# The weight split of a cross-interaction kernel moved ahead of unit 0's products, and three of its tiles split instead of taken whole

## The chip, the cores and the metric

The kernel runs on all 8 cores of one Trainium2 chip. The batch of 512 samples is cut into 8 parts of 64, one for each core, and the cores exchange nothing. The metric is the device time in microseconds of the slowest core. Each core has a TensorE (PE, matrix products into PSUM), a VectorE (DVE), a ScalarE (ACT), a GpSimd (POOL) and a SyncE (SP, which here issues most transfers). All of them run their own instruction lists in order and wait for each other through semaphores.

## The reference

Cut to what matters: 32 embedding rows of 64 numbers per sample are looked up, two layers of a compressed interaction network multiply fields in pairs and mix the products with a matrix, and a small network follows on the sums.

```python
e = jnp.stack([tbl_f[ids[:, f]] for f in range(32)], axis=1)     # (512, 32, 64)

def _cin_layer(h, h0, W, b):
    Wr = W.reshape(W.shape[0], h.shape[1], h0.shape[1])
    x = jnp.einsum('bhd,bmd,ohm->bod', h, h0, Wr) + b[None, :, None]
    return jax.nn.relu(x)

x1 = _cin_layer(e, e, W1, b1)                 # 128 outputs from 32 x 32 pairs
direct2 = _cin_layer(x1[:, :64], e, W2, b2)   # 128 outputs from 64 x 32 pairs
z = jnp.sum(jnp.concatenate([x1[:, 64:], direct2], axis=1), axis=-1)
h = jnp.concatenate([z, dense_ctx], axis=1)
h = jnp.maximum(h @ W_top1 + b_top1, 0.0)
h = jnp.maximum(h @ W_top2 + b_top2, 0.0)
y = h @ W_top3
```

## The kernel before

A core works in 8 **units** of 8 samples, each 512 columns wide (8 samples by 64 numbers). The pairs of a layer are laid on the 128 partitions in **tiles**: layer 1 has four tiles (0 to 3) and a smaller one called FAR, layer 2 has sixteen (0 to 15). For each tile DVE multiplies the two factors (`products1` into `feat1`, L409; `products2` into `feat2`, L441, always two tiles per instruction), and TensorE multiplies the tile by its weights and adds it to the unit's sum in PSUM (L759 and L756 for layer 1, `layer2` for layer 2).

A tile of layer 2 is multiplied in one of two ways. **Whole**: float32 weights times float32 products (L774), which the records show as two matmuls. **Split**: both factors are cut into a rounded part and what is left of it. ACT writes the rounded part of the products (`round_part`, L604) and POOL or DVE the rest (`form_rest`, L274 and L449). TensorE then makes three matmuls: part by rounded weights (L780), part by rest of the weights (L781), and rest by rounded weights (L784). The rest is multiplied four tiles later than the part (`REST_LAG`). The list `mults2(unit)` holds this order, and `whole(unit)` says which tiles are whole: 0, 15, 4, 8 and 12 in units 0 to 2, only 0 and 15 from unit 3 on, and before the change also 1, 2 and 3 in unit 0. In units 0 to 2 POOL forms all rests.

The split of the weights themselves happens once. Eleven of the sixteen weight tiles arrive in `w2_raw`, which lies in the buffer of products 12 to 14 (`feat2[:, 12:15]`). ACT rounds them into `w2_part` (L689), DVE subtracts (`split_w2`, L466) into `w2_rest`. Since the raw weights of tiles 1 to 3 are read from that buffer by the whole matmuls of unit 0, `products2(0, 6)` waits for the last of these (L519).

The order of work is written out by hand for each engine. At the start POOL issues 14 gathers (L264, two for each of units 0 to 6; from unit 2 on each pair waits until the gather two units before has landed), and only then begins with the rests of unit 0. Unit 0 gets its shifted copies of the rows from TensorE (`pick_part`, `pick_rest`, L797 and L800) through ACT copies (`copy_roll`, L664); later units get them by transfers on SP's queue. `relu1` (L640) makes a unit's layer-1 result, which L833 and L840 spread over the partitions for unit 0's layer 2. TensorE then runs layer 2 of unit 0 up to tile 7, layer 1 of unit 1, the rest of layer 2 of unit 0, layer 1 of unit 2, and from there unit by unit.

## Time and profile before

| | us |
|---|---|
| median of 3 runs | 157.21 (157.07 to 157.3) |
| the profiled execution, its own time | 157.76 |
| its span, slowest core (core 3) | 155.9 |
| spans of cores 0, 1, 2 | 153.5, 153.7, 152.9 |
| spans of cores 4, 5, 6, 7 | 153.2, 153.4, 152.3, 153.6 |
| TensorE busy on core 3 | 144.4 (93%) |
| DVE, ACT, POOL busy on core 3 | 125.0 (80%), 110.8 (71%), 124.5 (80%) |

Busy time is an average over the whole span. The first fifth of it is a start-up in which TensorE has gaps, the middle is a stretch in which TensorE is busy throughout, and the last few microseconds are a chain of small steps. The records of all eight cores are there, so a stretch can be read on the slowest core and on an ordinary one.

### The profile page before, as it was taken

What the parts mean: (1) busy time and instruction counts of PE and PEld (TensorE: products, weight loads), DVE (VectorE), ACT (ScalarE), POOL (GpSimd) and SP (SyncE); (2) the same over time, 40 slices, a digit from 0 to 9 for tenths busy, and PEclk for the clock granted to TensorE, in tenths of its full rate; (3) what the DMA queues carried; (4) which work ended last, traced back from release to release, by engine and by line L of the source; (5) the groups of instructions that cost most, each with busy time, mean ns of one, the idle gap of its engine ahead of it and who ended that gap; (6) DMA issues with size and microseconds to landing.
All of it is one profiled execution on the core that took longest, in us unless ns stands there. A gap on an engine that the chain in (4) does not pass through costs nothing.

```text
span 155.9 us, 2110 instructions; the slowest of 8 cores (152.3 to 155.9 us)
## 1 busy us (share of the span) xinstructions
PE 144.4 (93%) x512; PEld 93.5 (60%) x512; DVE 125.0 (80%) x135; ACT 110.8 (71%) x320; POOL 124.5 (80%) x102
## 2 busy tenths in 40 slices
PE   6869869499999999999999999999999999999974
PEld 5653523236646664667468756865687568776773
DVE  2179069999998759876999999889979991999751
ACT  3026174565466899589999987998999789889110
POOL 2765727495899499959899999999999999999100
PEclk9999999999999999999999999999999999999999
DMA  3676894739789379989706992878069403000000
GB/s 33 188 200 179 227 245 125 218 110 222 193 234 366 135 205 288 278 267 241 292 4 211 323 246 94 214 192 339 0 191 312 172 8 127 3 0 4 0 0 0
DMA packets 15822, 26.08 MB, mean 167 GB/s; under 512 B 2242, under 2 KB 4418, under 8 KB 15810
## 3 DMA queue, kind: packets, MB, share of 16 engines
q1 hardware_dynamic: 14722, 24.23, 51.7%
q0 software_dynamic: 512, 0.53, 2.7%
q10 hardware_dynamic: 576, 1.19, 2.5%
q8 instruction: 4, 0.07, 0.2%
q14 instruction: 8, 0.07, 0.2%
HBM read 21.87 MB, written 0.92 MB: 146 GB/s over the span
## 4 chain that ended last, share of the span: by engine, by line
PE 71%; DVE 10%; issue 9%; DMA 4%; ACT 3%; POOL 1%; DVEq 0%; ACTq 0%
PE banks L759 14%; PE banks L784 13%; PE banks L780 13%; PE banks L781 13%; PE banks L774 12%; DVE feat L441 4%; DMA gathered<-in_table,idx 3%; DVE feat L409 3%; DMA ids_sb<-in_ids 1%; PE banks L756 1%; PE banks L883 1%; ACT part L604 1%; PE banks L790 1%; ACT banks L645 1%; DVE w_rest L466 1%
## 5 line engine op out<-in xcount | busy, mean ns | idle before, releaser
L274 POOL TENSOR_TENSOR rest<-feat,part 128x512 fp32r<-128x512 f32 x80 | 107.6, 1381 | 9.8 <-ACT part L604 7.6
L441 DVE TENSOR_TENSOR feat<-banks,roll 128x1024 f32<-128x1024 f32 x64 | 75.2, 1214 | 12.4 <-ACT banks L624 7.2
L604 ACT ACTIVATE part<-feat 128x1024 fp32r<-128x1024 f32 (+1 forms) x62 | 55.5, 914 | 13.2 <-DVE feat L441 6.9
L780 PE MATMUL banks<-part,w_part 128*128 128x512 f32 x100 | 45.8, 458 | 2.7 <-ACT part L604 2.7
L784 PE MATMUL banks<-rest,w_part 128*128 128x512 f32 x100 | 39.8, 430 | 0.2 <-DVE rest L449 0.2
L781 PE MATMUL banks<-part,w_rest 128*128 128x512 f32 x100 | 39.5, 395 | 0.0
L645 ACT ACTIVATE banks<-banks,consts_sb 128x64 f32<-128x64 f32 x104 | 30.2, 302 | 0.0
L759 PE MATMUL banks<-feat,w_sb 128*128 128x512 f32 x64 | 29.2, 596 | 0.5 <-DVE feat L409 0.3
L774 PE MATMUL banks<-feat,w_whole 128*128 128x512 f32 x50 | 25.6, 594 | 1.6 <-DVE feat L441 1.6
L780 PEld LDWEIGHTS banks<-part,w_part 128*128 128x128 f32 x100 | 18.8, 188 | 11.2 <-ACT part L604 4.4
L784 PEld LDWEIGHTS banks<-rest,w_part 128*128 128x128 f32 x100 | 18.7, 188 | 8.6 <-issue 2.4
L645 ACT ACTIVATION_READ_ACCUMULATOR banks<-banks,consts_sb 128x1 f32 x104 | 23.3, 224 | 0.0
L781 PEld LDWEIGHTS banks<-part,w_rest 128*128 128x128 f32 x100 | 18.8, 188 | 7.3 <-issue 3.6
L264 POOL DMA_INDIRECT gathered<-in_table,idx x16 | 15.6, 974 | 8.0 <-issue 5.1
L759 PEld LDWEIGHTS banks<-feat,w_sb 128*128 128x128 f32 x64 | 11.9, 189 | 13.9 <-issue 12.1
L409 DVE TENSOR_TENSOR feat<-banks,roll 128x1024 f32<-128x1024 f32 x14 | 17.0, 1215 | 0.5 <-issue 0.5
L449 DVE TENSOR_TENSOR rest<-feat,part 128x512 fp32r<-128x512 f32 x20 | 16.7, 845 | 0.0
L774 PEld LDWEIGHTS banks<-feat,w_whole 128*128 128x128 f32 x50 | 9.4, 189 | 8.0 <-issue 6.7
L640 ACT ACTIVATE x<-banks,consts_sb 128x512 f32<-128x512 f32 x8 | 5.5, 690 | 7.8 <-PE banks L756 7.8
L624 ACT ACTIVATE banks<-xa 128x512 f32<-128x512 f32 x12 | 7.9, 655 | 0.0
L664 ACT ACTIVATE roll<-banks 128x1024 f32<-128x1024 f32 x4 | 4.1, 1024 | 4.3 <-PE banks L800 2.4
L794 PE MATMUL banks<-zeros 128*128 128x256 f32 x20 | 6.0, 466 | 1.2 <-DVE zeros L478 1.2
(63 smaller groups left out, 77.1 us busy)
## 6 DMA issues: line engine op xcount, KB each, us to landing
roll<-rows SPq DMA_DIRECT2D x56, 256.0 KB, 5.3
xa<-x SPq DMA_DIRECT2D x12, 256.0 KB, 2.5
same<-rows SPq DMA_DIRECT2D x7, 256.0 KB, 3.3
x_sides<-rows SPq DMA_DIRECT2D x14, 128.0 KB, 5.1
wt_sb<-in_wt SPq DMA_DIRECT2D x2, 512.0 KB, 6.5
rows<-gathered SPq DMA_DIRECT2D x7, 128.0 KB, 2.3
feat<-in_w ACTq DMA_DIRECT2D x1, 704.0 KB
feat<-in_w1ab SPq DMA_DIRECT2D x1, 512.0 KB
```

Of the source, the lines that this page charges most:

```text
L264: pool.indirect_dma_start(gathered[:, u, n * D:(n + 1) * D], None, table, bass.IndirectOffsetOnAxis(ap=idx[:, u * NG + n:u * NG + n + 1], ...
L274: nc.gpsimd.tensor_tensor(rest[:, k], feat2[:, q], part[:, k].bitcast(F32), ALU.subtract).then_inc(s_rest_pool, 1)
L409: nc.vector.tensor_tensor(feat1[:, tiles], x.unsqueeze(1).to_broadcast([P, GROUP, N]), shifted, ALU.mult).then_inc(s_pair1, 1)
L441: nc.vector.tensor_tensor(feat2[:, tiles], xa_ps[:, i].unsqueeze(1).to_broadcast([P, GROUP, N]), roll[:, u % ROLL_SLOTS, g * GROUP:(g + 1) ...
L449: nc.vector.tensor_tensor(rest[:, k], feat2[:, q], part[:, k].bitcast(F32), ALU.subtract).then_inc(s_rest_dve, 1)
L604: nc.scalar.activation(part[:, first:last + 1], feat2[:, tiles[0]:tiles[-1] + 1], ACT.Copy).then_inc(s_part, len(tiles))
L645: last = nc.scalar.activation(dst[:, cols], src[:, cols], ACT.Relu, bias=bias, accum_out=z[:, u * UB + b:u * UB + b + 1])
L759: nc.tensor.matmul(ps, w1_sb[:, tile], feat1[:, tile], start=start, stop=stop).then_inc(s_mult1, 1)
L774: nc.tensor.matmul(ps, whole_weights(u, q), feat2[:, q], start=start, stop=stop).then_inc(s_mult2, 1)
L780: nc.tensor.matmul(ps, w2_part[:, w], part[:, k], start=start, stop=False)
L781: nc.tensor.matmul(ps, w2_rest[:, w], part[:, k], start=False, stop=stop).then_inc(s_mult2, 1)
L784: nc.tensor.matmul(ps, w2_part[:, w], rest[:, k], start=start, stop=stop).then_inc(s_mult2, 1)
```

## The change

Tiles 1 to 3 of unit 0 are split like other tiles, so `whole` no longer has a case for unit 0, `whole_weights` is gone, ACT gets two more rounding instructions in unit 0 (tile 1; tiles 2 and 3), POOL three more rests there, and TensorE nine matmuls in place of three whole ones. The rounding and the splitting of the weights are cut in two (6 and 5 tiles) and moved ahead: on ACT before `relu1(0)`, on DVE before `products2(0, 0)`. TensorE now waits for both pieces before tile 1. `products2(0, 6)` waits for the split alone. The first pair of layer-1 products of unit 0 is made as two single tiles, and TensorE's layer-1 tile 0 waits for the first of them alone. POOL's late weight split waits for three roundings instead of two.

```diff
-WHOLE_UNIT0 = (1, 2, 3)
+FIRST_SPLIT = 6
 def whole(unit):
-    if unit == 0:
-        return WHOLE_FIRST + WHOLE_UNIT0
     return WHOLE_FIRST if unit < UNITS_FIRST else WHOLE
...
         def made1(unit, n):
-            return unit * (T1 // GROUP) + n + 1
+            return unit * (T1 // GROUP) + n + 2
...
-            def products1(u, n):
-                tiles = slice(n * GROUP, (n + 1) * GROUP)
+            def products1(u, n, tiles=None):
+                tiles = tiles or slice(n * GROUP, (n + 1) * GROUP)
...
-                dve.wait_ge(s_w2_part, 1)
+                dve.wait_ge(s_w2_part, 1 if stop == FIRST_SPLIT else 2)
...
-            products1(0, 0)
+            products1(0, 0, slice(0, 1))
+            products1(0, 0, slice(1, GROUP))
             products1(0, 1)
...
             split_far(0)
+            split_w2(0, FIRST_SPLIT)
+            split_w2(FIRST_SPLIT, T2 - NWF)
             products2(0, 0)
             products2(0, 1)
             products2(0, 2)
-            split_w2(0, T2 - NWF)
...
-            dve.wait_ge(s_w2_rest, 1)
-            dve.wait_ge(s_mult2, mult2(0, "whole", WHOLE_UNIT0[-1]))
+            dve.wait_ge(s_w2_rest, 2)
             products2(0, 6)
...
+            def round_w2(first, stop):
+                nc.scalar.activation(w2_part[:, NWF - NW + first:NWF - NW + stop], w2_raw[:, first:stop],
+                                     ACT.Copy).then_inc(s_w2_part, 1)
...
             round_far(0)
+            act.wait_ge(s_w2, 16)
+            round_w2(0, FIRST_SPLIT)
+            round_w2(FIRST_SPLIT, T2 - NWF)
             relu1(0)
             act.wait_ge(s_picked, 5)
             copy_roll(2, first_roll[:, 0:GROUP])
+            round_part(0, ROUNDS[0])
             act.wait_ge(s_picked, 6)
             copy_roll(3, last_roll)
-            act.wait_ge(s_w2, 16)
-            nc.scalar.activation(w2_part[:, NWF - NW:], w2_raw, ACT.Copy).then_inc(s_w2_part, 1)
+            round_part(0, ROUNDS[1])
...
-                        pe.wait_ge(s_pair1, made1(u, tile // GROUP))
+                        pe.wait_ge(s_pair1, 1 if (u, tile) == (0, 0) else made1(u, tile // GROUP))
...
-            pe.wait_ge(s_w2, 16)
-            layer2(0, mults2(0)[1:step_of(0, 5)])
-            pe.wait_ge(s_w2_rest, 1)
-            layer2(0, mults2(0)[step_of(0, 5):step_of(0, FIRST_TILES)])
+            pe.wait_ge(s_w2_rest, 2)
+            layer2(0, mults2(0)[1:step_of(0, FIRST_TILES)])
             layer1(1, MULT1[:T1])
```

TensorE, from tile 0 of unit 0's layer 2 to layer 1 of unit 1, with the semaphores each waits for. Before: tile 0, tiles 1 to 3 whole, tile 4 whole, tiles 5, 6 and 7 split, then layer 1 (L759).

```order
L774 MATMUL banks<-feat,w_whole 128x512 [waits s_pair2,s_first_roll,s_w2_whole]
L774 MATMUL banks<-feat 128x512 [waits s_pair2,s_w2]
L774 MATMUL banks<-feat 128x512 [waits s_pair2] x2
L774 MATMUL banks<-feat,w_whole 128x512 [waits s_pair2]
L780 MATMUL banks<-part,w_part 128x512 [waits s_part,s_w2_rest]
L781 MATMUL banks<-part,w_rest 128x512
...
L759 MATMUL banks<-feat,w_sb 128x512 [waits s_pair1] x4
```

Now, in the same place: L781 and L782 are part by rounded weights and part by rest of the weights, L785 is the rest of the products, made by POOL (tile 1's behind tile 5, tile 2's behind tile 6, tile 3's behind tile 7), and L765 is layer 1 of unit 1.

```order
L775 MATMUL banks<-feat,w_whole 128x512 [waits s_pair2,s_first_roll,s_w2_whole]
L781 MATMUL banks<-part,w_part 128x512 [waits s_part,s_w2_rest]
L782 MATMUL banks<-part,w_rest 128x512
...
L775 MATMUL banks<-feat,w_whole 128x512 [waits s_pair2]
...
L785 MATMUL banks<-rest,w_part 128x512 [waits s_rest_pool]
...
L765 MATMUL banks<-feat,w_sb 128x512 [waits s_pair1] x4
```

Three matmuls that wait for POOL (L785, one for each of tiles 1 to 3) now stand ahead of layer 1 of unit 1; before there was none.

ACT, from the layer-1 copies of unit 0 to its layer-2 parts. Before, the weights (L689) come after all four copies of the shifted rows:

```order
L664 ACTIVATE roll<-banks 128x1024 [waits s_pair1] x2
L591 ACTIVATE part_x<-feat_x 64x512 [waits s_far]
L640 ACTIVATE x<-banks,consts_sb 128x512 [waits s_mult1]
L664 ACTIVATE roll<-banks 128x1024 [waits s_picked] x2
L689 ACTIVATE w_part<-feat 128x1408 [waits s_w2]
L619 ACTIVATE banks<-same 128x512 [waits s_same1,s_first_roll]
```

Now, where L663 is the weights, L639 is `relu1` and L603 is `round_part`:

```order
L590 ACTIVATE part_x<-feat_x 64x512 [waits s_far]
L663 ACTIVATE w_part<-feat 128x768 [waits s_w2]
L663 ACTIVATE w_part<-feat 128x640
L639 ACTIVATE x<-banks,consts_sb 128x512 [waits s_mult1]
L667 ACTIVATE roll<-banks 128x1024 [waits s_picked]
L603 ACTIVATE part<-feat 128x512 [waits s_pair2]
L667 ACTIVATE roll<-banks 128x1024 [waits s_picked]
L603 ACTIVATE part<-feat 128x1024 [waits s_pair2]
```

The weights moved from behind the copies to ahead of `relu1(0)`, and the parts of tiles 1 to 3 stand between and behind the last two copies.

## Rows read from the trace of the kernel before

**Rows 1.** Cores view, an ordinary and the slowest core: span, mean granted clock

```profile
core 1: 153.7 us, clock 1.000
core 3: 155.9 us, clock 1.000
```

**Rows 2.** Windows, core 1: stretch; busy us (count) of PE, PEld, DVE, ACT, POOL; clock

```profile
105.00:120.00 15.00, 15.00 (x56) 10.24 (x55) 14.11 (x14) 13.71 (x45) 15.00 (x12) 1.00 0.66 174
```

**Rows 3.** Timeline, core 1, TensorE: start us, us, engine, line, what, [idle before <-releaser]

```profile
19.90 1.02 PE L774 MATMUL banks<-feat,w_whole 128*128 128x512 f32 x2
...
23.33 1.02 PE L774 MATMUL banks<-feat,w_whole 128*128 128x512 f32 x2
...
26.17 0.50 PE L780 MATMUL banks<-part,w_part 128*128 128x512 f32 x1 [1.35 <-issue]
...
27.29 1.98 PE L759 MATMUL banks<-feat,w_sb 128*128 128x512 f32 x4
29.55 1.99 PE L759 MATMUL banks<-feat,w_sb 128*128 128x512 f32 x4 [0.28 <-DVE feat L409]
...
32.73 0.39 PE L780 MATMUL banks<-part,w_part 128*128 128x512 f32 x1
...
34.83 1.02 PE L790 MATMUL banks<-x,spread_sb 128*128 128x512 f32 x2
...
40.35 3.59 PE L759 MATMUL banks<-feat,w_sb 128*128 128x512 f32 x8
```

**Rows 4.** Timeline, POOL: core 1 (first two rows), core 5 (last row)

```profile
25.47 0.94 POOL L264 DMA_INDIRECT gathered<-in_table,idx  x1 [0.27 <-issue]
26.44 8.71 POOL L274 TENSOR_TENSOR rest<-feat,part 128x512 fp32r<-128x512 f32 x7
...
25.05 8.71 POOL L274 TENSOR_TENSOR rest<-feat,part 128x512 fp32r<-128x512 f32 x7
```

**Rows 5.** Timeline, core 1: DVE and ACT between layer 1 and layer 2 of unit 0

```profile
15.01 0.74 DVE L388 SCALAR_TENSOR_TENSOR split_x<-part_x,consts_sb,feat_x 64x512 fp32r<-64x512 f32 x1 [0.17 <-issue]
18.31 3.49 DVE L441 TENSOR_TENSOR feat<-banks,roll 128x1024 f32<-128x1024 f32 x3 [2.56 <-PE banks L833]
21.72 1.61 DVE L466 TENSOR_TENSOR w_rest<-feat,w_part 128x1408 fp32r<-128x1408 f32 x1
...
14.36 0.62 ACT L591 ACTIVATE part_x<-feat_x 64x512 fp32r<-64x512 f32 x1
16.41 0.69 ACT L640 ACTIVATE x<-banks,consts_sb 128x512 f32<-128x512 f32 x1 [1.43 <-PE banks L756]
...
19.24 1.02 ACT L664 ACTIVATE roll<-banks 128x1024 f32<-128x1024 f32 x1 [0.88 <-PE banks L800]
20.16 1.37 ACT L689 ACTIVATE w_part<-feat 128x1408 fp32r<-128x1408 f32 x1
```

**Rows 6.** DMA view, core 1, 14.75 to 15.9 us, ACT's queue: packets, MB, share

```profile
q10 hardware_dynamic: 93, 0.18, 40.3%
```

**Rows 7.** Timeline, core 0: a DVE weight split and a POOL gather that met

```profile
21.48 1.61 DVE L466 TENSOR_TENSOR w_rest<-feat,w_part 128x1408 fp32r<-128x1408 f32 x1
...
22.02 1.88 POOL L264 DMA_INDIRECT gathered<-in_table,idx  x1 [1.93 <-DMA gathered<-in_table,idx]
```

**Rows 8.** Timeline, layer 1 of units 3 and 4: core 1 (first two rows), core 3

```profile
56.33 3.59 PE L759 MATMUL banks<-feat,w_sb 128*128 128x512 f32 x8
...
72.89 3.59 PE L759 MATMUL banks<-feat,w_sb 128*128 128x512 f32 x8
...
59.74 3.59 PE L759 MATMUL banks<-feat,w_sb 128*128 128x512 f32 x8
...
75.38 3.59 PE L759 MATMUL banks<-feat,w_sb 128*128 128x512 f32 x8
```

**Rows 9.** Timeline, core 3: DVE's first layer-2 products, and layer 1 of unit 1

```profile
20.82 3.49 DVE L441 TENSOR_TENSOR feat<-banks,roll 128x1024 f32<-128x1024 f32 x3 [5.06 <-issue]
...
30.69 1.98 PE L759 MATMUL banks<-feat,w_sb 128*128 128x512 f32 x4
```

More of the change, by code:

```diff
@@ L295, in _ @@
                             gather(u, n)
-                    pool.wait_ge(s_w2_part, 2)
+                    pool.wait_ge(s_w2_part, 3)
                     nc.gpsimd.tensor_tensor(w2_rest[:, 0:NWF - NW], w2_whole[:, NW:], w2_part[:, 0:NWF - NW].bitcast(F32),
@@ L408, in products1 @@
                     dve.wait_ge(s_mult1, mult1(u - 1, tiles.stop - 1))
-                nc.vector.tensor_tensor(feat1[:, tiles], x.unsqueeze(1).to_broadcast([P, GROUP, N]),
+                nc.vector.tensor_tensor(feat1[:, tiles], x.unsqueeze(1).to_broadcast([P, tiles.stop - tiles.start, N]),
                                         shifted, ALU.mult).then_inc(s_pair1, 1)
@@ L757, in layer1 @@
                     else:
-                        pe.wait_ge(s_pair1, made1(u, tile // GROUP))
+                        pe.wait_ge(s_pair1, 1 if (u, tile) == (0, 0) else made1(u, tile // GROUP))
                         nc.tensor.matmul(ps, w1_sb[:, tile], feat1[:, tile], start=start, stop=stop).then_inc(s_mult1, 1)
-            def whole_weights(u, q):
-                if u == 0 and q in WHOLE_UNIT0:
-                    return w2_raw[:, W2_ORDER.index(q) - NWF]
-                return w2_whole[:, W2_ORDER.index(q)]
             def layer2(u, steps):
@@ L773, in layer2 @@
                         pe.wait_ge(s_pair2, pair2(u, q // GROUP))
-                        nc.tensor.matmul(ps, whole_weights(u, q), feat2[:, q],
+                        nc.tensor.matmul(ps, w2_whole[:, W2_ORDER.index(q)], feat2[:, q],
                                          start=start, stop=stop).then_inc(s_mult2, 1)
```

## The prediction

> **What bounds the kernel now.** I read the cores view first. An ordinary core spans 153.7 us (core 1), and core 3 is 2.2 us longer [rows 1]. The windows view says why a start-up change counts in full: in 105 to 120 us TensorE is busy for 15.00 of 15.00 us at a granted clock of 1.00, and so is POOL [rows 2]. From unit 1 on TensorE works through, so whatever makes its start-up longer or shorter is carried to the end. The timeline then shows the start-up on core 1. TensorE takes tile 0 of unit 0's layer 2 at 19.90 us and ends tiles 0 to 3, all whole, at 23.33. After tiles 4 and 5 it idles for 1.35 us until the part of tile 6 is there at 26.17. Layer 1 of unit 1 begins at 27.29, and layer 1 of unit 2, the last step of the start-up, at 40.35 [rows 3]. POOL issues its last gather at 25.47 and forms seven rests from 26.44 on [rows 4]. In that order nothing waits for these, since the first rest is multiplied only behind tile 9, after layer 1 of unit 1.
>
> What TensorE pays for each kind of tile follows from starts, not from the durations shown: four whole tiles in 3.43 us (19.90 to 23.33) make 0.86 each, and nine matmuls of the split kind in 2.10 us (32.73 to 34.83) make 0.233 each, so 0.70 for a split tile [rows 3].
>
> **The change part by part.** Single tiles in layer 1. DVE makes three pairs in 3.49 us [rows 5], so 1.16 for a pair; two singles cost that and one more fixed part, 0 to 0.2 us, and I take 0.1. TensorE can begin layer 1 earlier, but it gains nothing by it: its last matmul there, FAR, needs `split_x`, which ends on DVE at 15.01 + 0.74 = 15.75, behind all these products, and `relu1` follows at 16.41, released by that matmul [rows 5]. So the result comes 0 to 0.2 us later, 0.1 taken.
>
> Weights ahead on ACT. The rounding took 1.37 us in one piece [rows 5]; two pieces take 1.4 to 1.6. They go into the 1.43 us in which ACT waits between `part_x` (ended 14.98) and `relu1` [rows 5]. That is full to the brim: 0 to 0.2 us late, and `relu1` is already counted 0.1 late. The load must be there at 15.0: from 14.75 us on only 0.18 MB of ACT's queue are still on the way, less than the whole weights (0.32 MB) which that queue issues last [rows 6], so I take it as landed.
>
> Weights ahead on DVE. 1.61 us in one piece, 1.6 to 1.8 in two, inside the 2.56 us for which DVE waits ahead of its first layer-2 products at 18.31 [rows 5]. Hidden, and it takes 1.6 us out of DVE's list behind 21.72: products of tiles 6 and 7 come 1.5 us earlier.
>
> Three tiles split. On TensorE 3 x (0.70 - 0.86) = -0.48 us. On ACT two roundings, about 0.6 and 1.0 us going by the copies of like size [rows 5]. Tile 1's goes between the last two copies, where 0.88 us are idle [rows 5], at 19.7 to 20.2; the copy behind it then ends near 21.2, and tiles 2 and 3 near 22.2. TensorE then goes through tile 0 (to 20.8), tile 1, a wait of 1 us for tile 2, tiles 2 and 3 to 23.2, tile 4, tile 5: at 24.5 it stands at the rest of tile 1.
>
> And there is the cost. The three rests of tiles 1 to 3 are POOL's, ahead of all others, and in TensorE's list they stand ahead of layer 1 of unit 1. POOL is not free before 26.44 and takes 8.71 / 7 = 1.24 us for a rest [rows 4]. So the rest of tile 1 is there at 27.7, of tile 2 at 28.9, of tile 3 at 26.44 + 3.73 = 30.17. With its matmul and the handover (0.35) layer 1 of unit 1 begins at 30.5 instead of 27.29: 3.2 us later. The wait at 24.5 also swallows what the front loses: up to 3 us there cost nothing. Queued behind it on TensorE are layer 1 and the FAR tile of unit 1, and behind these the spread that unit 1's products need.
>
> From there to layer 1 of unit 2 stand, in bare work, 8 half-tiles of layer 1 at 0.43, five steps at 0.86 (tiles 8, 12, 15, two spreads) and 19 split matmuls at 0.233: 3.44 + 4.30 + 4.43 = 12.2 us. Before it took 40.35 - 27.29 = 13.06 [rows 3], with waits for DVE and FAR which DVE's lead now removes. Layer 1 of unit 2 begins at 42.7, 2.35 us later. POOL's later rests keep ahead: the eighth of the eleven is there near 36.4 us, and TensorE wants it no sooner than 40.
>
> After that 0.9 us come back on core 1: between units 3 and 4 it took 72.89 - 56.33 = 16.56 us, while core 3, which came 3.4 us later, took 15.64 [rows 8]. A core that comes later does not meet that stall. Net for core 1: 2.35 - 0.9 = +1.45 us. On core 5 POOL is free at 25.05, 1.4 us sooner than on core 1 [rows 4], so the rise is about 1 us less and there is less to get back: core 1 stays among the slowest.
>
> One more term, from DVE and POOL meeting. On core 0 a gather that usually takes 0.94 us took 1.88: it started at 22.02 during the weight split and ended at 23.90, 0.81 after that split's end at 23.09 [rows 7]. The split now runs at about 15.8 to 17.5, over other gathers. On core 1 that can push POOL's gathers, and so its first rest, back by 0 to 0.9 us; where the old place was hit, as on core 0, it is taken out. I take +0.15, so +1.6 in all.
>
> The Trainium skill has this as a rule: "SBUF — State Buffer", on the shared port pair, says that VectorE with two SBUF inputs and GpSimd hold that pair exclusively and for a whole instruction. Rows 7 agree. By that rule in full a gather met by both pieces would lose their 1.8 us and the time would be 160.4; the trace shows 0.94 lost, so I stay with the smaller term.
>
> **How it stands to the median.** The profiled execution took 157.76 us, 1.8 more than its longest span; the median is 157.21. Core 3 was longest there because its first layer-2 products start at 20.82 after 5.06 us of idle time which no wait explains, and its layer 1 of unit 1 only at 30.69 [rows 9]. Without that stall the execution would be 153.7 + 1.8 = 155.5, below the median. So the timed runs have a slowest core of some 155.4 us, and the trace doesn't tell what holds it. If it is an ordinary start-up, only later or with more stalls, the change adds its 1.6 us: 157.21 + 1.6 = 158.8. That is my forecast, with 157.9 to 159.6 around it (0.7 us for the stall that comes back or doesn't, 0.8 for POOL).
>
> **The rivals.** *Not slower: the stall of core 3 belongs to every run.* Then the slowest core is bound by DVE and ACT in front, not by POOL. In the changed order its delay falls into the wait for the rests: POOL would be free there by about 25 (as on core 5), DVE ends its first products at 22.0, and tiles 6 and 7 come at 28, so layer 1 of unit 1 begins near 29.5 instead of 30.69, and with 0.5 us of TensorE work and the waits saved core 3 ends 1.7 us sooner, at 154.2. The slowest is then core 1 at 153.7 + 1.6 = 155.3: 157.1 us in all. It decides as soon as such a stall is 1.6 us or longer in the timed runs. For it speaks that 157.21 - 1.8 lies that far above every ordinary core, against it that seven of eight cores show no stall.
>
> *The front end is what counts.* If gathers land a good 2 us sooner in the timed runs than in this trace, POOL is free near 24.4 and the rests are no bound. Then TensorE's 0.48 us and part of the 1.35 us wait are gained, about 1 us: 156.2. On cores 1 and 5 the rests begin only at 26.44 and 25.05 [rows 4], so little speaks for it.
>
> *More than forecast.* TensorE's idle stretch ahead of the rest of tile 1 is 3.2 us, more than twice its longest here on core 1 [rows 3]. If the lower clock level (1.2 instead of 2.4 GHz) follows, the next 3 us of matmuls take twice as long, about 1.5 us: 160.3. The same time comes out if both weight pieces hit gathers. The granted clock of core 1 is 1.000 throughout [rows 1]. The Trainium skill, "TensorE: Matmul & The Clock Gate" (HAM oscillation), says that long idle gaps bring TensorE back to the lower clock; no row here shows it in the start-up.
>
> **How the numbers follow.** Forecast (157.9 to 159.6, about 158.8): 0.55, all slower. Stall of core 3 (156.7 to 157.7, about 157.1): 0.28, of which faster 0.09, within 0.2% 0.11, slower 0.08. Front end (156.2): 0.08, of which faster 0.05, same 0.03. More than forecast (160.3): 0.09, slower. A step of 0.2% (0.3 us) is about what a measurement of this kernel can tell from no change. Together: slower 0.72, same 0.14, faster 0.14. The range runs from 156.8 to 159.7: it leaves out the front end's case (most of 0.08), the upper one (0.09) and the lower edge of the stall's.
>
> **What would show it.** Right: in the changed kernel's timeline TensorE has one wait of 2 to 3.5 us at the first L785 of unit 0, ended by POOL; POOL's first three rests lie back to back from about 25 to 26.5 us; layer 1 of unit 1 (L765) begins 2 to 3.5 us later on ordinary cores, layer 1 of unit 2 by 1.3 to 2.8; `relu1` stands within 0.2 us of where it was, with both weight pieces between `part_x` and it. Wrong: a first L785 that waits for nothing, POOL's rests well before 25 us, `relu1` late by more than the wait swallows, or ordinary cores whose spans do not grow.

## The result and the profile after

The changed kernel takes 160.18 us (median; 159.36 to 161.57) where the kernel before took 157.37 in the same sitting: a ratio of 1.0158, 95% interval 1.0110 to 1.0206. It is slower, as forecast, but 0.5 us beyond the upper end of the range. (Here and below a ratio compares the runs in the faster of the kernel's two states, and a median takes in all runs; where they differ, go by the ratio.) The profiled execution took 160.63 us, 1.9 more than its longest span. The cores view, against [rows 1], shows that every core grew. Its clock is a mean over the span, and only a part of what is missing there is new. On some cores TensorE is at the lower level in its last microseconds, in the kernel before too (cores 0, 4, 5 and 7 there read 0.984 to 0.991): core 6's 0.986 is all of that kind, from 153.24 us on, while core 3 has two such stretches, 27.24 to 34.07 us and from 153.53 on.

```profile
core 0: 157.4 us, clock 0.989
core 1: 156.7 us, clock 0.989
...
core 3: 158.7 us, clock 0.962
...
core 6: 157.8 us, clock 0.986
```

The front went as planned, 0.3 us late. On core 1 (timeline: DVE rows, then ACT rows), against [rows 5], ScalarE rounds both weight pieces between `part_x` and `relu1` (L639), VectorE splits them in its gap, and that gap shrinks from 2.56 to 0.87 us:

```profile
16.03 1.69 DVE L464 TENSOR_TENSOR w_rest<-feat,w_part 128x768 fp32r<-128x768 f32 x2
18.60 3.49 DVE L439 TENSOR_TENSOR feat<-banks,roll 128x1024 f32<-128x1024 f32 x3 [0.87 <-PE banks L834]
...
15.17 1.46 ACT L663 ACTIVATE w_part<-feat 128x768 fp32r<-128x768 f32 x2
16.69 0.69 ACT L639 ACTIVATE x<-banks,consts_sb 128x512 f32<-128x512 f32 x1
```

Then comes the cost, where it was looked for. TensorE on core 1, against [rows 3]:

```profile
22.40 0.50 PE L781 MATMUL banks<-part,w_part 128*128 128x512 f32 x1 [0.72 <-issue]
...
24.52 0.39 PE L782 MATMUL banks<-part,w_rest 128*128 128x512 f32 x1
27.76 0.50 PE L785 MATMUL banks<-rest,w_part 128*128 128x512 f32 x1 [2.84 <-POOL rest L272]
...
28.99 0.79 PE L785 MATMUL banks<-rest,w_part 128*128 128x512 f32 x1
...
30.86 4.07 PE L765 MATMUL banks<-feat,w_sb 128*128 128x512 f32 x8
...
43.49 2.74 PE L765 MATMUL banks<-feat,w_sb 128*128 128x512 f32 x6
```

And GpSimd (POOL) on the same core, against [rows 4]:

```profile
16.36 1.44 POOL L262 DMA_INDIRECT gathered<-in_table,idx  x1 [2.01 <-DMA gathered<-in_table,idx]
...
24.24 0.94 POOL L262 DMA_INDIRECT gathered<-in_table,idx  x1 [2.79 <-DMA gathered<-in_table,idx]
25.45 0.94 POOL L262 DMA_INDIRECT gathered<-in_table,idx  x1 [0.27 <-issue]
26.43 13.64 POOL L272 TENSOR_TENSOR rest<-feat,part 128x512 fp32r<-128x512 f32 x11
```

TensorE stands 2.84 us for the first of eleven rests, which GpSimd cannot begin before its last gather is out. Layer 1 of unit 1 begins at 30.86 (27.29 before) and layer 1 of unit 2 at 43.49 (40.35): 3.14 us later, not 2.35.

The windows view of core 3, the slowest, shows what was not in the sum. The columns are the stretch, its length, the busy us (count) of PE, PEld, DVE, ACT and POOL, the granted clock, the DMA share and GB/s:

```profile
15.00:25.00 10.00, 8.94 (x28) 4.58 (x26) 8.91 (x11) 8.07 (x12) 4.63 (x5) 1.00 0.78 210
25.00:30.00 5.00, 1.83 (x4) 1.38 (x5) 4.94 (x5) 2.81 (x4) 4.71 (x5) 0.72 0.63 132
30.00:35.00 5.00, 5.00 (x10) 2.58 (x9) 1.35 (x3) 1.23 (x2) 5.00 (x5) 0.59 0.94 254
35.00:40.00 5.00, 5.00 (x17) 3.04 (x17) 4.37 (x5) 2.11 (x4) 5.00 (x5) 1.00 1.00 261
```

Full clock before the wait, part of it lost during and behind it, full clock again after 35 us. In core 3's TensorE timeline the same is seen in the distance from one matmul's start to the next:

```profile
28.16 0.79 PE L785 MATMUL banks<-rest,w_part 128*128 128x512 f32 x1 [3.21 <-POOL rest L272]
28.76 0.63 PE L781 MATMUL banks<-part,w_part 128*128 128x512 f32 x1
29.18 0.63 PE L782 MATMUL banks<-part,w_rest 128*128 128x512 f32 x1
...
31.32 4.96 PE L765 MATMUL banks<-feat,w_sb 128*128 128x512 f32 x8
36.12 1.02 PE L775 MATMUL banks<-feat,w_whole 128*128 128x512 f32 x2
```

From 28.76 to 29.18 it is 0.42 us for a matmul that takes 0.233 at full clock, and behind it 0.43 again and again: the lower of the two levels (1.2 GHz, not 2.4). Layer 1 of unit 1 takes 4.80 us instead of 3.43. From layer 1 of unit 1 to layer 1 of unit 2 it is 13.52 us on core 3, 12.5 to 13.3 on five others, and 12.15 on cores 2 and 6, where the clock stayed up. The lower level costs something ahead of layer 1 as well: from the first L785 to L765 it is 2.82 and 2.81 us on cores 2 and 6, 3.07 to 3.16 on the other six. Together that is 0.7 to 1.7 us on six cores, 0.8 on core 1 and 1.7 on core 3.

How long TensorE stood does not decide it alone. Cores 5 and 6, timeline and window of each:

```profile
26.43 0.50 PE L785 MATMUL banks<-rest,w_part 128*128 128x512 f32 x1 [1.36 <-POOL rest L272]
30.00:35.00 5.00, 5.00 (x11) 2.11 (x10) 3.52 (x5) 1.02 (x2) 5.00 (x6) 0.83 0.96 226
...
27.50 0.50 PE L785 MATMUL banks<-rest,w_part 128*128 128x512 f32 x1 [2.50 <-POOL rest L272]
30.00:35.00 5.00, 5.00 (x13) 2.52 (x14) 2.33 (x4) 1.18 (x2) 5.00 (x5) 1.00 0.72 219
```

Core 5 lost the full clock (at 28.31 us) behind waits of 1.36 and 0.28 us, core 6 kept it behind one of 2.50.

### The profile page after: what moved, and what is told of

It reads as the page before. It is cut to its first block, busy times and chain, and to the rows that moved or that the text cites. A ratio compares the mean times of both kernels' runs of the same rounds, so it can differ in the third digit from the quotient of the medians.

```text
span 158.7 us, 2131 instructions; the slowest of 8 cores (154.2 to 158.7 us)
## 1 busy us (share of the span) xinstructions
PE 149.0 (94%) x515; PEld 97.8 (62%) x515; DVE 124.7 (79%) x137; ACT 112.3 (71%) x323; POOL 127.9 (81%) x105
## 4 chain that ended last, share of the span: by engine, by line
PE 74%; DMA 9%; POOL 7%; issue 4%; ACT 3%; DVE 2%; DVEq 0%; ACTq 0%; POOLq 0%
PE banks L765 16%; PE banks L785 14%; PE banks L781 14%; PE banks L782 13%; PE banks L775 12%; DMA gathered<-in_table,idx 7%; POOL gathered L262 5%; PE banks L882 2%; DMA ids_sb<-in_ids 1%; POOL rest L272 1%; ACT part L603 1%; PE banks L791 1%; ACT banks L644 1%; PE banks L762 1%; PE banks L877 1%
## 5 line engine op out<-in xcount | busy, mean ns | idle before, releaser
L272 POOL TENSOR_TENSOR rest<-feat,part 128x512 fp32r<-128x512 f32 x83 | 110.6, 1371 | 5.8 <-ACT part L603 5.5
L603 ACT ACTIVATE part<-feat 128x512 fp32r<-128x512 f32 (+1 forms) x64 | 57.3, 910 | 9.4 <-issue 3.4
L781 PE MATMUL banks<-part,w_part 128*128 128x512 f32 x103 | 48.0, 466 | 1.1 <-issue 0.7
L785 PE MATMUL banks<-rest,w_part 128*128 128x512 f32 x103 | 42.0, 438 | 3.4 <-POOL rest L272 3.2
L782 PE MATMUL banks<-part,w_rest 128*128 128x512 f32 x103 | 41.2, 400 | 0.0
L765 PE MATMUL banks<-feat,w_sb 128*128 128x512 f32 x64 | 30.1, 615 | 0.0
L785 PEld LDWEIGHTS banks<-rest,w_part 128*128 128x128 f32 x103 | 19.6, 191 | 13.1 <-POOL rest L272 5.4
L781 PEld LDWEIGHTS banks<-part,w_part 128*128 128x128 f32 x103 | 19.7, 191 | 10.4 <-issue 5.0
L782 PEld LDWEIGHTS banks<-part,w_rest 128*128 128x128 f32 x103 | 19.7, 191 | 7.7 <-issue 3.8
L262 POOL DMA_INDIRECT gathered<-in_table,idx x16 | 15.9, 995 | 9.9 <-DMA gathered<-in_table,idx 5.1
L765 PEld LDWEIGHTS banks<-feat,w_sb 128*128 128x128 f32 x64 | 12.8, 200 | 13.3 <-issue 12.1
L639 ACT ACTIVATE x<-banks,consts_sb 128x512 f32<-128x512 f32 x8 | 5.5, 690 | 11.6 <-PE banks L762 11.5
L795 PE MATMUL banks<-zeros 128*128 128x256 f32 x20 | 7.3, 547 | 1.2 <-DVE zeros L476 1.2
L795 PEld LDWEIGHTS banks<-zeros 128*128 128x128 f32 x20 | 5.7, 291 | 2.4 <-DVE zeros L476 1.2
```

What stands on the lines that cost most here:

```text
L262: pool.indirect_dma_start(gathered[:, u, n * D:(n + 1) * D], None, table, bass.IndirectOffsetOnAxis(ap=idx[:, u * NG + n:u * NG + n + 1], ...
L272: nc.gpsimd.tensor_tensor(rest[:, k], feat2[:, q], part[:, k].bitcast(F32), ALU.subtract).then_inc(s_rest_pool, 1)
L603: nc.scalar.activation(part[:, first:last + 1], feat2[:, tiles[0]:tiles[-1] + 1], ACT.Copy).then_inc(s_part, len(tiles))
L765: nc.tensor.matmul(ps, w1_sb[:, tile], feat1[:, tile], start=start, stop=stop).then_inc(s_mult1, 1)
L781: nc.tensor.matmul(ps, w2_part[:, w], part[:, k], start=start, stop=False)
L782: nc.tensor.matmul(ps, w2_rest[:, w], part[:, k], start=False, stop=stop).then_inc(s_mult2, 1)
```

## The experiments

Times are medians of runs beside runs of the kernel before on the same chip, whose medians were 157.26, 157.40 and 157.34 us in the three sittings. Theory W: TensorE's wait for GpSimd is the cause. Rival F: the edits at the front cost by themselves. Theory C: the wait costs twice, since the lower clock follows.

**Undo the split of tiles 1 to 3, keep the front** (run whole123):

```diff
+WHOLE_UNIT0 = (1, 2, 3)
 def whole(unit):
+    if unit == 0:
+        return WHOLE_FIRST + WHOLE_UNIT0
...
-            pe.wait_ge(s_w2_rest, 2)
-            layer2(0, mults2(0)[1:step_of(0, FIRST_TILES)])
+            pe.wait_ge(s_w2, 16)
+            layer2(0, mults2(0)[1:step_of(0, 5)])
+            pe.wait_ge(s_w2_rest, 2)
+            layer2(0, mults2(0)[step_of(0, 5):step_of(0, FIRST_TILES)])
```

> The changed kernel with one part undone: unit 0 takes tiles 1 to 3 whole again (their weights read raw), while the weight split ahead of the products and the two single tiles of the first layer-1 pair stay. If the wait of TensorE for GpSimd's rests of tiles 1 to 3 is the cause (2.8 to 3.2 us at 24.9 us, and the slow matmuls behind it), layer 1 of unit 1 starts at 27.0 to 27.7 us again and the time is 157.0 to 157.8 us. If the edits at the front cost by themselves (the two DVE pieces of the weight split that meet gathers, the two ACT pieces ahead of relu1), more than half of the loss stays: 158.8 us or more, with layer 1 of unit 1 a microsecond or more late.

Measured: 157.13 us, ratio 0.9969 (0.9935 to 1.0004). Layer 1 of unit 1 starts at 25.7 to 26.3 us, even a microsecond sooner than before, since tile 6 no longer waits for the late split. The whole loss went with the three split tiles, and the front costs nothing by itself: rival F falls. The port term of the sum (+0.15) is not tested by it: the weight pieces run over gathers in this kernel too (on core 1 a gather at 16.16 us took 1.41 us instead of 0.94), but here TensorE does not wait for GpSimd's first rests, so a later start of them would not show.

**The same work, the rests later in TensorE's list** (run rest_late):

```diff
+LATE, LATE_LAG = (1, 2, 3), 7
+
+def lag(unit, q):
+    return LATE_LAG if unit == 0 and q in LATE else REST_LAG
...
-        if q - REST_LAG in parts(unit):
-            order.append(("rest", q - REST_LAG))
+        order += [("rest", r) for r in parts(unit) if r + lag(unit, r) == q]
```

> The changed kernel with the matmuls of the rests of tiles 1 to 3 of unit 0 moved from behind tiles 5 to 7 to behind tiles 8 to 10, so behind layer 1 of unit 1; nothing else. If the wait is the cause, TensorE doesn't stand over 1 us before layer 1 of unit 1, which starts at 26 to 28.5 us, and the granted clock from 28 to 36 us is 1.0. What is then late is GpSimd: its 11 rests run from 26.4 to 40.1 us, the last one holds the end of unit 0, layer 1 of unit 2 starts at about 41.2 us and the time is 158.1 us (157.2 to 158.6). If the wait is not the cause, the time stays at 159.5 to 160.7 us.

Measured: 157.48 us, ratio 1.0005 (0.9978 to 1.0032). All edits of the change are in it, and only the place of three matmuls differs. Core 1's timeline, TensorE and then POOL:

```profile
25.95 1.98 PE L771 MATMUL banks<-feat,w_sb 128*128 128x512 f32 x4
...
40.22 0.50 PE L791 MATMUL banks<-rest,w_part 128*128 128x512 f32 x1 [0.74 <-POOL rest L278]
...
41.42 3.17 PE L771 MATMUL banks<-feat,w_sb 128*128 128x512 f32 x7
...
26.52 13.65 POOL L278 TENSOR_TENSOR rest<-feat,part 128x512 fp32r<-128x512 f32 x11
```

The early wait is gone, and the last rest, 40.2 us, now ends last in unit 0, as expected; layer 1 of unit 2 came at 41.42 (41.2 expected). The wait is the cause.

**Keep the wait, keep TensorE busy in it** (run warm):

```diff
+KEEP = 7
...
                     else:
+                        if (u, q) == (0, 1):
+                            for _ in range(KEEP):
+                                nc.tensor.matmul(banks[:, 1, 0:2 * P], zeros[:, 0:P], zeros[:], start=True, stop=True)
                         wait_rest(pe, u, q)
```

> The changed kernel with seven matmuls of zeros (128x256, float32, into a bank that layer 1 of unit 1 starts afresh) ahead of the matmul that waits for the rest of tile 1 of unit 0: TensorE is busy for most of the wait, and the wait itself stays as long. If the idle time is what the lower clock follows from, the granted clock from 28 to 36 us is 1.0 on all cores, layer 1 of unit 2 starts 12.2 us behind layer 1 of unit 1 (12.6 to 13.5 in the changed kernel) and the time is 159.0 us (158.3 to 159.5). If the clock falls for another reason, the granted clock there stays at 0.6 to 0.85 and the time at 159.8 to 160.7 us.

Measured: 159.19 us, ratio 1.0112 (1.0073 to 1.0152). Core 3, two windows and the timeline of TensorE:

```profile
25.00:30.00 5.00, 4.59 (x21) 3.30 (x19) 4.94 (x5) 2.92 (x5) 4.85 (x5) 1.00 0.69 151
30.00:35.00 5.00, 5.00 (x13) 2.48 (x14) 2.52 (x4) 1.02 (x3) 5.00 (x5) 1.00 0.76 235
```

```profile
24.67 3.19 PE L787 MATMUL banks<-zeros 128*128 128x256 f32 x14
27.50 0.58 PE L789 MATMUL banks<-rest,w_part 128*128 128x512 f32 x1
...
30.25 3.59 PE L766 MATMUL banks<-feat,w_sb 128*128 128x512 f32 x8
33.68 1.02 PE L776 MATMUL banks<-feat,w_whole 128*128 128x512 f32 x2
...
42.40 1.88 PE L766 MATMUL banks<-feat,w_sb 128*128 128x512 f32 x4
```

GpSimd's first rest begins no earlier (26.1 us on the mean of the eight cores, 26.0 in the changed kernel), but the clock stays at 1.00, layer 1 takes 3.43 us again, and from layer 1 of unit 1 to that of unit 2 it is 12.14 to 12.16 us on all eight cores. With more work the time is 1.0 us shorter by the medians (160.18 against 159.19) or 0.7 by the ratios; the two intervals overlap, the rows don't. Theory C holds in the rows. Its price in the time is not firm. By the ratios some 0.7 of the 2.5 us (0.0158 x 157.3) would be the clock and 1.8 the wait. But the mean span of the eight cores, over the runs of the ratios, is 155.9 us in both kernels (154.2 in the kernel before); what is smaller in warm is how far the slowest core lies above that mean, 1.35 us instead of 2.19 (1.3 in the kernel before).

**The single tiles alone, in the kernel before** (run single):

```diff
-            products1(0, 0)
+            products1(0, 0, slice(0, 1))
+            products1(0, 0, slice(1, GROUP))
...
-            return unit * (T1 // GROUP) + n + 1
+            return unit * (T1 // GROUP) + n + 2
```

> The kernel before with one part of the change alone: the first pair of layer-1 products of unit 0 as two single tiles. TensorE can start its first layer-1 tile 0.5 us earlier, but its fourth tile, and the far block behind it, still wait for the same products. No difference: 157.3 us (156.9 to 157.8), ratio 0.997 to 1.003. If the front bounds and the early tile is worth its 0.5 us, 156.7 us; if the extra VectorE instruction delays the chain, 157.6 us.

Measured: 158.03 us, ratio 1.0005 (0.9961 to 1.0049): no difference, as expected.

**Free GpSimd earlier** (run gather6):

```diff
-GATHERED_FIRST, GATHERS_AHEAD = 7, 2
+GATHERED_FIRST, GATHERS_AHEAD = 6, 2
```

> The changed kernel with the two gathers of unit 6 moved on GpSimd from before the rests of unit 0 to behind them, beside those of unit 7; nothing else. If GpSimd's late start is the cause, it forms the rests of unit 0 from about 21.5 us, one by one as ACT's rounded parts come, TensorE waits for none of them over 0.5 us, layer 1 of unit 1 starts at 26.4 us (its third tile at 28.3 us, when DVE has made the products), layer 1 of unit 2 at 39.6 us, and the time is 156.5 us (156.0 to 157.3). If something else in the change is the cause, the time stays over 159 us.

Measured: 161.30 us, ratio 1.0225 (1.0180 to 1.0271). This missed by 5 us, and on the other side. The timeline of core 5 (DVE, POOL, TensorE) shows an instruction of 64x128 elements that lasts 5.38 us:

```profile
22.38 5.38 DVE L386 SCALAR_TENSOR_TENSOR w1x_split<-w1x_part,consts_sb,w1x_sum 64x128 fp32r<-64x128 f32 x1
...
21.68 0.94 POOL L262 DMA_INDIRECT gathered<-in_table,idx  x1 [0.27 <-issue]
22.64 4.96 POOL L272 TENSOR_TENSOR rest<-feat,part 128x512 fp32r<-128x512 f32 x4
...
30.22 0.80 PE L781 MATMUL banks<-part,w_part 128*128 128x512 f32 x1 [4.80 <-ACT part L603]
```

It reads two tensors from SBUF, as GpSimd's rests do, and it ends at 27.76, 0.16 us behind the fourth rest in a row (22.64 + 4.96 = 27.60). On cores 0, 1, 3, 4 and 7 it began while the first of four rests was under way, and took 4.47 to 4.59 us, again to the end of the fourth. On cores 2 and 6 it took 0.35: on core 2 GpSimd happened to wait for ScalarE at that moment:

```profile
21.86 0.35 DVE L386 SCALAR_TENSOR_TENSOR w1x_split<-w1x_part,consts_sb,w1x_sum 64x128 fp32r<-64x128 f32 x1
...
20.31 1.28 POOL L272 TENSOR_TENSOR rest<-feat,part 128x512 fp32r<-128x512 f32 x1 [0.26 <-issue]
22.16 8.74 POOL L272 TENSOR_TENSOR rest<-feat,part 128x512 fp32r<-128x512 f32 x7 [0.57 <-ACT part L603]
```

VectorE's products stood behind it, then ScalarE's roundings, then TensorE, and the lower clock came on top (0.50 in 30 to 35 us on core 3). In the changed kernel as it stands, GpSimd's late start keeps the two apart.

**Is it the instruction's form?** (run g6_tt, on top of gather6):

```diff
+                if half:
+                    nc.vector.tensor_tensor(w1x_split[held, half], w1x_sum[held], w1x_part[held].bitcast(F32),
+                                            ALU.subtract).then_inc(s_w1_ready, 1)
+                    return
                 split_rows(w1x_split[held, half], w1x_sum[held], w1x_part[held], minus_sb[held, 0:1]).then_inc(s_w1_ready, 1)
```

> The run gather6 with one instruction in another form at the same place: the split of the second half of w1x is a plain subtraction of two SBUF tensors (64x128) instead of a product with a column and a sum. That changes what is computed for these 64 rows of weights, so its time alone is read. If GpSimd's run of rests holds up any VectorE instruction with two SBUF inputs until the run ends, it takes 4 to 5.5 us again on five to seven cores and the time is 160.5 to 162 us. If it is the form with the column alone, or if the port changes hands between two rests (as for VectorE's own rests, 0.7 to 1.3 us beside GpSimd's in units 3 to 6), it takes 0.3 to 1.4 us, and the time is that of g6_fix, 156.5 to 158 us.

Measured: 161.45 us. The plain subtraction took 4.46 to 5.50 us on cores 0, 1, 2 and 5, over a run of four rests each time, and 0.29 to 0.38 on the others, where GpSimd had a gap. So it is not the form with the column; what the two forms share is two inputs in SBUF.

**Move that instruction out of the way** (run g6_fix, with unit 6's gathers moved as in gather6):

```diff
             split_w2(FIRST_SPLIT, T2 - NWF)
+            split_w1x(1)
             products2(0, 0)
             products2(0, 1)
             products2(0, 2)
-            split_w1x(1)
```

> The kernel with unit 6's gathers moved (run gather6) and one VectorE instruction moved as well: the split of the second half of w1x (64x128, two inputs and a column, all in SBUF), from behind the third pair of products of unit 0 to the 0.8 us gap ahead of the first pair, where GpSimd forms no rests yet. In gather6 it took 4.47 to 5.38 us instead of 0.35 on six cores, ending 0.12 to 0.16 us after GpSimd's fourth rest in a row; on cores 2 and 6 it took 0.35, and their spans were 151.2 and 152.8 us. If that wait for GpSimd's run of rests is all that spoilt gather6, it takes 0.35 us everywhere, layer 1 of unit 1 starts 13.7 to 14.1 us behind layer 1 of unit 0 on all cores, layer 1 of unit 2 another 12.7 us later, spans are 151 to 153.5 us and the time is 154.3 us (153.2 to 155.5). If another VectorE instruction is held in its place, some core again stands 4 to 5 us and the time is over 158 us.

Measured: 157.09 us, ratio 0.9978 (0.9954 to 1.0003). The mechanism held: the instruction takes 0.35 us, and layer 1 of unit 1 starts 14.0 to 14.2 us behind layer 1 of unit 0 on every core. The time did not: 2.8 us over the 154.3 expected. Layer 1 of unit 2 starts at 38.2 to 40.4 us, but from there to layer 1 of unit 3 it takes 16.2 to 18.4 us, where 16.0 is bare work. Core 4, timeline of DVE and ACT, and a window:

```profile
33.93 1.23 DVE L407 TENSOR_TENSOR feat<-banks,roll 128x1024 f32<-128x1024 f32 x1 [3.29 <-issue]
...
40.53 0.60 ACT L612 ACTIVATE banks<-x_sides 128x512 f32<-128x512 f32 x1 [3.16 <-DMA x_sides<-rows]
```

```profile
40.00:50.00 10.00, 9.68 (x30) 5.24 (x29) 8.89 (x11) 6.74 (x17) 9.33 (x9) 1.00 0.97 272
```

VectorE and ScalarE wait for loads, with a DMA share of 0.97 (the last number but one). ScalarE's row names them; for VectorE's the profile names no releaser, but the second of the two roll loads that it needs there landed at 33.9 us, just as it starts. Whoever comes earlier waits there.

**The same two moves without the change** (run b_g6_fix), the diff of g6_fix put into the kernel before:

> The kernel before (weights split late, tiles 1 to 3 whole) with the same two moves: unit 6's gathers behind the rests of unit 0, and the second half of w1x split ahead of the first products. If GpSimd is late only because of the three rests that the change adds, the moves bring the kernel before nothing: layer 1 of unit 1 at 26.9 to 27.7 us, time 157.2 us (156.6 to 157.8). If GpSimd's late start held the kernel before as well, further on in unit 0, it gains 1 us or more and the time is 154.5 to 156.2 us.

Measured: 157.32 us, ratio 0.9990 (0.9965 to 1.0015): nothing, as expected if GpSimd only binds where the change makes it.

**The good front and the free GpSimd together** (run whole123_g6_fix), the diffs of whole123 and g6_fix:

> The front that held up (weights split ahead, single tiles, tiles 1 to 3 whole, as in whole123) together with the two moves of g6_fix: GpSimd's rests from 22 us on, w1x split early. Layer 1 of unit 1 starts at 25.7 to 26.3 us as in whole123, layer 1 of unit 2 at 38.6 to 39.2 us, with no wait for GpSimd left in unit 0. If the loads of 30 to 50 us bind from there, that brings nothing over whole123 and g6_fix: 157.0 us (156.5 to 157.4). If they don't, 155 to 156 us.

Measured: 157.36 us, ratio 0.9969 (0.9928 to 1.0009). Layer 1 of unit 2 starts at 38.4 to 39.8 us, and the gain is gone by layer 1 of unit 3, 16.2 to 18.6 us later.

**Half of each roll load** (run g6_fix_half, on top of g6_fix; `HALF_FROM` is 2, and the half of a slot that no load fills is set to zero at VectorE's start or holds an earlier unit's rows):

```diff
-                    sp.dma_start(roll[:, u % ROLL_SLOTS, j], roll_src(u, j)).then_inc(s_roll[u % ROLL_SLOTS][g], 16)
+                    cols = N if u < HALF_FROM else N // 2
+                    sp.dma_start(roll[:, u % ROLL_SLOTS, j, 0:cols], roll_src(u, j, cols)).then_inc(s_roll[u % ROLL_SLOTS][g], 16)
```

> The run g6_fix with half the columns (256 of 512) in every roll load of units 2 to 7; the other half of the slot holds zeros or what an earlier unit left, so the output is not the reference's and only the time is read. In g6_fix layer 1 of unit 2 starts at 38.2 to 40.4 us (40.1 to 40.8 before), but unit 1 then takes 16.2 to 18.4 us to layer 1 of unit 3 instead of 16.0, with a DMA share of 0.92 to 1.03 from 30 to 50 us. If the loads are what takes the front's gain away, unit 1 takes 16.0 us on all cores, layer 1 of unit 3 starts at 54.2 to 56 us, spans are 150.5 to 152.5 us and the time is 153.5 us (152.8 to 154.5). If it is another wait, the time stays at 156.5 to 157.5 us.

Measured: 156.60 us, ratio 0.9950 (0.9912 to 0.9989), and it still takes 17 to 18 us from layer 1 of unit 2 to that of unit 3 on all cores. This missed: the bytes of the roll loads are worth half a microsecond at most (156.60 against 157.09, with intervals that overlap). VectorE and ScalarE still wait at the same places (0.7 to 3.4 us ahead of layer 1's products of unit 2, 2.0 to 3.5 ahead of the copy of `x_sides`). What in these loads binds, their number, the time at which they are issued or the order on the SP queue, stays open.

**`x_sides` issued early** (run sides, in the changed kernel):

```diff
+            def sides(u):
+                load_sides(u)
+                sp.wait_ge(s_store[u + 1], 16)
+                load_sides(u + 1)
...
-                if u % 2 == 0:
-                    load_sides(u)
-                    sp.wait_ge(s_store[u + 1], 16)
-                    load_sides(u + 1)
+                if u == 2 or u == 6:
+                    sides(u)
...
                 load_layer2(u - 1)
+                if u == 3:
+                    sp.wait_ge(s_store[4], 16)
+                    sides(4)
                 load_xa(u - 1)
```

> The changed kernel with one move on the SP queue: the four loads of x_sides for units 4 and 5 are issued ahead of the loads of xa of unit 2 (which wait 5 to 7 us for ScalarE's relu of unit 2) instead of behind them, the stores of units 6 and 7 and the first loads of unit 4. If the stall of 0.5 to 1.6 us of TensorE in unit 2 (layer 1 of unit 3 to layer 1 of unit 4 takes 15.6 to 15.9 us without it, 16.4 to 17.6 on cores 0, 1, 6 and 7 of the changed kernel) is ScalarE waiting for x_sides, whose issue moves with relu and so doesn't absorb a delay, that distance is 15.6 to 15.9 on all cores. Its worth in the time of the slowest core: about 0.5 us, 159.6 us (158.8 to 160.3), since the slowest core is not always one that stalls. If it is something else, the distances stay.

This tests a step of the prediction that failed, 0.9 us coming back between units 3 and 4. They did not: on core 1 that stretch took 75.92 - 59.48 = 16.44 us after the change (16.56 before, [rows 8]), and on cores 0, 6 and 7 it grew to 16.96, 17.61 and 16.97. The timeline of core 6 of the changed kernel, ACT, TensorE and the SP queue:

```profile
67.67 0.60 ACT L612 ACTIVATE banks<-x_sides 128x512 f32<-128x512 f32 x1 [3.19 <-DMA x_sides<-rows]
...
70.48 0.50 PE L781 MATMUL banks<-part,w_part 128*128 128x512 f32 x1 [1.42 <-ACT part L603]
...
50.86 1.20 SPq L333 DMA_DIRECT2D xa<-x  x2
...
57.46 3.11 SPq L325 DMA_DIRECT2D x_sides<-rows  x4
```

TensorE waits for ScalarE, ScalarE for `x_sides` of unit 4. These loads stand on the SP queue behind `xa` of unit 2, which waits for ScalarE's relu of unit 2, and that moves with TensorE. The issue of `xa` was at 48.47 us before, 50.86 after; of `x_sides` at 54.12 before, 57.46 after. With `x_sides` issued early, the distance is 15.64 to 15.66 us on all eight cores:

```profile
59.88 3.60 PE L771 MATMUL banks<-feat,w_sb 128*128 128x512 f32 x8
...
75.53 2.73 PE L771 MATMUL banks<-feat,w_sb 128*128 128x512 f32 x6
```

(core 1 of the run sides). So the cause of the stall is shown. Its worth is small: 160.11 us, ratio 1.0102 (1.0045 to 1.0160), an interval that overlaps that of the changed kernel; the longest core is then one that waits long for GpSimd (core 0, whose first rest begins at 27.54 us).

**Both together** (run g6_fix_sides), the diffs of g6_fix and sides:

> The run g6_fix and the run sides together: GpSimd free early, w1x split early, x_sides loaded early. If both waits are what is left on the slowest cores, all spans lie between 150.8 and 152.5 us and the time is 153.6 us (152.8 to 154.6), 0.3 to 1 us under g6_fix alone.

Measured: 161.73 us, ratio 1.0215 (1.0162 to 1.0268), a miss. In this fast front the same four loads, ahead of `xa` of unit 2, make that late: on core 0 `xa` lands 7.4 us after its issue (3.1 in g6_fix), ScalarE waits 3.66 us for it until 54.93, and TensorE 3.28 us behind that. The queue is full there (DMA share 1.03 in 50 to 56 us), and what goes first makes something else last.

No version that computes the reference's output beats the kernel before beyond its measurement: whole123, whole123_g6_fix and g6_fix, at 0.9969, 0.9969 and 0.9978, have 1.000 just inside their intervals. That of g6_fix_half lies below 1, but it leaves out half of the roll loads.

## Why the prediction missed

*What bounds, and the front.* The front held in the main. ScalarE's two pieces lie between `part_x` and `relu1`, whose distance is unchanged (2.04 us, 2.05 before); `relu1` itself came 0.28 us later on core 1, where 0.2 at most was forecast, and the wait swallowed it. VectorE's split is hidden; the wait for tile 2 is 0.72 us (1 forecast); TensorE ends tile 5 at 24.75 (24.5). Runs whole123 and single show that the front costs nothing. That whatever makes the start-up longer or shorter is carried to the end held for the delay alone: whole123 begins layer 1 of unit 1 about 1.2 us sooner, and at layer 1 of unit 3 it is no longer ahead (56.5 us on the mean, 56.3 before on the seven cores without a stall in front).

*The wait for GpSimd.* Held nearly to the row. Its rests begin at 26.43 (26.44 forecast), the rests of tiles 1 and 2 are multiplied at 27.76 and 28.99 (27.7 and 28.9). Layer 1 of unit 1 begins at 30.86 (30.5), 0.3 of it by the clock. Runs whole123 and rest_late show that the loss is this wait. The 12.2 us of bare work that follow are 12.15 where the clock stays up. Without the clock's 0.8 us layer 1 of unit 2 would begin on core 1 at 42.7, as forecast.

*The clock: this step failed.* The sum let TensorE go on at full speed behind a 3.2 us wait. The lower level was priced (1.5 us, 160.3) but kept out of the sum, as the upper rival with 0.09, on the ground that core 1's granted clock was 1.000 throughout. That row came from a core without such a wait, whose longest idle time at that place was 1.35 us, so it could say nothing about one of 3 us. Other cores of the same trace show that the level can fall in this kernel, at its end, among matmuls of 64 columns with 0.82 us of idling between two groups; a window of core 5 before, with 0.54 granted:

```profile
148.00:153.00 5.00, 3.50 (x20) 2.80 (x19) 0.54 (x3) 0.61 (x2) 0.00 (x0) 0.54 0.00 0
```

In the changed kernel the clock fell on six of eight cores around the wait and cost 0.7 to 1.7 us of TensorE's time there, 0.8 on core 1; run warm, which keeps TensorE busy, keeps the clock up on all eight and brings the time to 159.19, inside the range (0.7 to 1.0 us less, a price that is not firm, as said there). The Trainium skill, "TensorE: Matmul & The Clock Gate" (HAM oscillation), says that long idle gaps bring the lower clock back; the trace agrees on core 3, with 0.59 granted in 30 to 35 us behind 3.21 us of idling. Cores 5 and 6 show that the longest gap does not decide it alone.

*0.9 us back between units 3 and 4: failed.* Taken from two cores of one trace, of which the later had no stall. Run sides shows what the stall is: a load queued behind a wait that moves with TensorE. A delay at the front shifts both, and is not absorbed. It stood in the sum with -0.9, and 0.11 came back on core 1. That core's span grew by 3.0 us (153.7 to 156.7), not 1.45; the clock makes one half of this miss and the stall the other. So it is luck in part that the 1.8 us which the ratios leave without the clock lie near the forecast's 1.6: by the rows of core 1 that sum should have been 2.2. Why the time rose by less than core 1's span is not shown.

*The port term: not settled.* +0.15 taken. On core 1 nothing came of it: a gather took 1.44 us instead of 0.94, but GpSimd then waits 2.79 us for a landing all the same. Over the eight cores GpSimd's first rest begins at 25.6 and 25.8 us on the mean in the profiles of the kernel before and of single, at 26.0 to 26.3 in the five with the new front and all 14 gathers ahead (the changed kernel, whole123, rest_late, warm, sides), so the term may be 0.3 to 0.7; a single core moves by more than 1 us from profile to profile. Where two engines that meet did cost microseconds is another place (run gather6).

*The rivals.* The stall of core 3 [rows 9] came in no core of the changed kernel's profile. What holds the slowest core of an ordinary run was left open. Two things show. In the profile of whole123 the three longest cores took 17.5 to 17.9 us from layer 1 of unit 2 to that of unit 3 instead of 16.0, and core 0 of single 18.2. On all four ScalarE stands 2.7 to 3.2 us ahead of its copy of `x_sides` and 1.3 to 1.4 ahead of that of `same` there, so in these profiles it is loads, not VectorE's start. And the end of the kernel differs by up to 1.3 us with the clock: from layer 1 of unit 7 to the last instruction it is 34.4 to 34.5 us on cores 1, 2, 3 and 6 of the kernel before, where the clock stays up, 34.6 to 35.7 on the other four; core 3 of the changed kernel took 35.8, so 1.3 of its 158.7 us lie there and not in the start-up.

## What to carry to other kernels

If an edit puts a wait of a few microseconds on TensorE where it had none, add to the wait what the matmuls around it may lose to the lower clock (here 0.7 to 1.7 us on six cores, nothing on two); a trace that has no such wait can't tell you that it is free. Before you count on a stall to swallow a delay, follow its chain back to the first link: a load that stands in a queue behind something that TensorE releases comes later by the same amount. And before you start an engine earlier, look at what its lateness keeps apart.

## What the runs showed of the hardware

In runs gather6 and g6_tt a VectorE instruction with two SBUF inputs that met a run of GpSimd instructions without a gap waited for the end of the whole run, not of one of them: 0.35 us became 4.46 to 5.50, to the end of the fourth rest, on ten of sixteen cores, even where VectorE had started 0.26 us ahead of the first (core 5 of gather6). Where GpSimd had a gap between two rests it took 0.29 to 0.38. The Trainium skill, "SBUF — State Buffer" (Who interferes with whom), says that two such instructions contend and that whoever issues first holds the port pair for its whole instruction. That the two contend agrees with these rows; that the lock lasts for one instruction, and goes to the one that came first, does not. VectorE's own rests in later units did get in after one of GpSimd's (78.82 us on core 1 of the changed kernel: 1.29 us, while GpSimd's next took 1.74 instead of 1.28), so when the port changes hands between two of GpSimd's instructions is open. An instruction of the same form with one input in PSUM ran beside GpSimd's rests at full speed: `split_x` of unit 1 took 0.75 us at 34.51 us on core 0 of gather6, 0.74 in unit 0, where GpSimd made no rests yet.
